# Staging slots, key copies from two queues and a bounce of reciprocals in a one-core transformer layer

### What does this kernel compute?

```python
q = (x @ Wq + bq)                       # 32 heads of 16
k, v = (x @ Wk + bk), (x @ Wv + bv)     # 8 heads of 16, each shared by 4 query heads
scores = einsum('bhqd,bhkd->bhqk', q, k) / sqrt(16) + causal_mask
out = softmax(scores) @ v @ Wo + bo
x = layernorm(x + out)
gate, up = (x / 128) @ w_gate.T, (x / 128) @ w_up.T          # 1376 wide, ternary weights
inter = trunc(clip(silu(gate) * up * 128, -128, 127))
x = layernorm(x + trunc(clip(inter @ w_down.T * 128, -128, 127)))
```

### What does the change do?

It does the following.
- **Own slots.** The first four staged chunks get a slot each, in memory that attention outputs use later; `slot_free` waits only from the seventh staged chunk on.
- **Order of chunks and loads.** Up front are now K, Q block 3, V, then Q block 0 and Q block 1. The weights of the first three lie side by side, so each first load is 128x384 and the second 128x384 (before: 128x256 in two blocks, then 128x384 and 128x128). PE multiplies these three chunks input chunk by input chunk. Query heads are worked on in the order of blocks 3, 0, 1, 2.
- **K copies from two queues.** Of the first K chunk only the half of the heads that goes first is needed at the start. Its four copies of the high part are issued on ACT, the two of the low part on SP. The second half's six follow on SP, after the first Q chunk. Half 1's K copies are issued in four portions, at passes 6 to 9.
- **Reciprocals of one row per head.** For output chunks 0 to 4 SP copies one row of sums per head, laid out as 128x32 (`sums`). DVE takes the reciprocal of that (`invert_sums`), one pass earlier than before. SP then writes it to a DRAM tensor, waits until it is there, and reads it back repeated 16 times into `o_sum` (`spread_inverse`). DVE multiplies two passes later than before. Chunks 5 to 7 keep the full reciprocal.
- **Late loads in pieces.** Wo in four pieces, x by tokens in four, the two weight tiles at different passes, from pass 22 to 30.

The diff, cut to its core:

```diff
-    K, V = 0, 2
-    COLUMN = (D, 0, D + P, P, 2 * P, 3 * P)
-    QCHUNK = (1, 3, 4, 5)
-
-    SEQ = [(0, 0), (0, 1), (0, 2), (0, 3), (0, 4), (0, 5), (1, 0), (1, 2), (1, 1), (1, 3), (1, 4), (1, 5)]
+
+    K, V = 4, 5
+    Q_ORDER = (3, 0, 1, 2)
+    COLUMN = tuple(P * q for q in Q_ORDER) + (D, D + P)
+
+    SEQ = [(0, K), (0, 0), (0, V), (0, 1), (0, 2), (0, 3), (1, K), (1, V), (1, 0), (1, 1), (1, 2), (1, 3)]
     STACKED = [e for e in SEQ if e[1] != V]
     UPFRONT = 5
 
...
-    V_AT = 8
+    V_AT = 9
     PROJECT_AT = {32: 0, 33: 1, 34: 2, 35: 3}
-    WO_AT = range(23, 27)
-    BO_AT = range(27, 31)
-    GU_AT = range(30, 32)
+    X2_AT = 2
+    WO_AT = range(24, 28)
+    BO_AT = range(28, 32)
+    GU_AT = range(31, 33)
+
+    BOUNCED = 5
 
     def chunk_bank(e):
         return {0: 3, 1: 4, 2: 5, 3: 6}.get(e, 7)
 
+    def out_chunk(ch):
+
+        return ch // 4, Q_ORDER[ch % 4]
+
+    def inverse_at(ch):
+
+        return UNIT * ch + UNIT - 1 + LAGV + 2
+
     def o_at(ch):
 
-        return UNIT * ch + UNIT - 1 + LAGV + 3
+        return inverse_at(ch) + (3 if ch < BOUNCED else 1)
...
+        sums = keep("sums", [P, 2, 32], F32)
+        inverse_sums = nc.dram_tensor("inverse_sums", [BOUNCED, H // 4, HALF], F32, kind="Internal").ap()
...
+        first_hi = tile("first_hi", [P, 4, HALF], F32R, r_o0)
+        first_lo = tile("first_lo", [P, 4, HALF], F32R, r_o0 + 8 * KB)
...
+        def high_part(n):
+            return first_hi[:, n, :] if n < 4 else t_hi[:, n % 2, :]
+
+        def low_part(n):
+            return first_lo[:, n, :] if n < 4 else t_lo[:, n % 2, :]
+
         def slot_free(engine, n):
 
-            if n >= 2:
+            if n >= 6:
                 half, m = STACKED[n - 2]
...
+        W4 = 4 * HD
+
+        def stack_keys(engine, n, gh, rs):
+
+            half = STACKED[n][0]
+            rows = slice(W4 * gh, W4 * gh + W4)
+            for r in rs:
+                if r == 1:
+                    engine.wait_ge(chunk_lo, n + 1)
+                else:
+                    engine.wait_ge(chunk_hi, n + 1)
+                src = (low_part(n) if r == 1 else high_part(n))[rows]
+                for a in range(2):
+                    engine.dma_start(KT[half][W4 * a + r:W4 * a + W4:4, a, 4 * gh:4 * gh + 4, :].bitcast(F32),
+                                     src.bitcast(F32)).then_inc(k_in[gh], 16)
...
             for c in range(C):
-
-                sp.dma_start(column_blocks(w_raw[:, c, :], slice(0, 5, 4)),
-                             column_blocks(w_qkv[c * P:(c + 1) * P, :], slice(0, 5, 4))).then_inc(w_in[c], 16)
+                sp.dma_start(w_raw[:, c, 3 * P:QKV], w_qkv[c * P:(c + 1) * P, 3 * P:QKV]).then_inc(w_in[c], 16)
...
-                sp.dma_start(w_raw[:, c, P:D], w_qkv[c * P:(c + 1) * P, P:D]).then_inc(w2_in[c], 16)
-                sp.dma_start(w_raw[:, c, D + P:QKV], w_qkv[c * P:(c + 1) * P, D + P:QKV]).then_inc(w2_in[c], 16)
+                sp.dma_start(w_raw[:, c, 0:3 * P], w_qkv[c * P:(c + 1) * P, 0:3 * P]).then_inc(w2_in[c], 16)
...
-                sp.dma_start(o_sum[rows, ch % 2, :], o_cols[1:P:2, group % 2, :]).then_inc(o_in[ch % 2][gi], 16)
+                if ch < BOUNCED:
+
+                    sp.dma_start(sums[rows, ch % 2, :], o_cols[1:P:32, group % 2, :]).then_inc(o_in[ch % 2][gi], 16)
+                else:
+                    sp.dma_start(o_sum[rows, ch % 2, :], o_cols[1:P:2, group % 2, :]).then_inc(o_in[ch % 2][gi], 16)
+
+            def spread_inverse(ch):
+
+                sp.wait_ge(sum_inv, ch + 1)
+                sp.dma_start(inverse_sums[ch], sums[:, ch % 2, :]).then_inc(inverse_out, 16)
+                sp.wait_ge(inverse_out, 16 * (ch + 1))
+                sp.dma_start(o_sum[:, ch % 2, :], inverse_sums[ch].unsqueeze(1).to_broadcast([H // 4, HD, HALF])).then_inc(inverse_in, 16)
+
+            def load_wo(c):
+                sp.dma_start(wo_raw[:, c, :], w_o[c * P:(c + 1) * P, :]).then_inc(wo_in[c], 16)
+
+            def load_x1(k):
+                sp.dma_start(x1[:, 2 * k:2 * k + 2, :],
+                             x_tok[2 * k * P:2 * (k + 1) * P, :].rearrange("(t p) d -> p t d", p=P)).then_inc(x1_in[k], 16)
 
             def weights(t, slot):
                 sp.dma_start(gu_raw[:, slot], w_gate_up[t]).then_inc(raw_in[slot], 16)
                 sp.dma_start(wd_raw[:, slot], w_down[t]).then_inc(raw_in[slot], 16)
 
             key_ones(0)
-            stack_k(0, 0)
-            stack_q(1)
-            stack_k(0, 1)
+            stack_q(1, (0, 1))
+            stack_keys(sp, 0, 1, (1,))
+            stack_q(1, (2,))
+            stack_keys(sp, 0, 0, (0, 2, 1))
             stack_q(2)
             stack_q(3)
...
-                        stack_k(n, 1)
-                    else:
+                    if STACKED[n][1] != K:
                         stack_q(n)
+                if 6 <= i <= 9:
+
+                    stack_keys(sp, 5, *((1, (0, 2)), (1, (1,)), (0, (0, 2)), (0, (1,)))[i - 6])
                 if i - LAGV >= 2 and (i - LAGV) % 2 == 0:
                     outputs((i - LAGV) // 2 - 1)
-                if i == 23:
-                    sp.wait_ge(acc_done, len(SEQ))
-                    sp.dma_start(wo_raw[:, :, :], w_o.rearrange("(c p) n -> p c n", p=P)).then_inc(wo_in, 16)
+                for ch in range(BOUNCED):
+                    if i == inverse_at(ch) + 1:
+                        spread_inverse(ch)
+                if i == 22:
                     sp.wait_ge(st_done, 3 * HSTEPS)
                     sp.dma_start(bo_rows[:, :], b_o.partition_broadcast(P)).then_inc(bo_in, 16)
-                    sp.dma_start(x1[:, :, :], x_tok.rearrange("(t p) d -> p t d", p=P)).then_inc(x1_in, 16)
-                if i == 26:
-                    weights(0, 0)
-                    weights(1, 1)
+                if i in (23, 24):
+                    sp.wait_ge(acc_done, len(SEQ))
+                    load_wo(2 * (i - 23))
+                    load_wo(2 * (i - 23) + 1)
+                if i in (25, 26):
+                    load_x1(i - 25)
+                if i in (27, 28):
+                    weights(i - 27, i - 27)
+                if i in (29, 30):
+                    load_x1(i - 27)
...
-                    if e == 2:
-                        pe.wait_ge(w_hi, 2 * (C + c + 1))
-                        pe.wait_ge(w_lo, 2 * (C + c + 1))
+                    if e == 3:
+                        pe.wait_ge(w_hi, 3 * C + c + 1)
+                        pe.wait_ge(w_lo, 3 * C + c + 1)
...
             for c in range(C):
-                pe.wait_ge(w_hi, 2 * (c + 1))
-                pe.wait_ge(w_lo, 2 * (c + 1))
+                pe.wait_ge(w_hi, 3 * (c + 1))
+                pe.wait_ge(w_lo, 3 * (c + 1))
                 pe.wait_ge(x_hi, c + 1)
                 pe.wait_ge(x_lo, c + 1)
-                products(0, c)
-                products(1, c)
-            chunk(2)
+                for e in range(3):
+                    products(e, c)
...
-            for e in range(UPFRONT):
+            high(0)
+            high(1)
+            act.wait_ge(kt_zero, 1)
+            stack_keys(act, 0, 1, (0, 2))
+            for e in range(2, UPFRONT):
                 high(e)
...
+                dve.wait_ge(w_hi, 3 * (c + 1))
                 nc.vector.tensor_tensor(wl[:, c, D:D + P], by_d(w_raw, c), wh[:, c, D:D + P].bitcast(F32),
                                         ALU.subtract).then_inc(w_lo, 1)
-                nc.vector.tensor_tensor(wl[:, c, 0:P], by_parity(w_raw, c, 0, P), wh[:, c, 0:P].bitcast(F32),
+                nc.vector.tensor_tensor(wl[:, c, 3 * P:D], by_parity(w_raw, c, 3 * P, D), wh[:, c, 3 * P:D].bitcast(F32),
+                                        ALU.subtract).then_inc(w_lo, 1)
+                nc.vector.tensor_tensor(wl[:, c, D + P:QKV], w_raw[:, c, D + P:QKV], wh[:, c, D + P:QKV].bitcast(F32),
                                         ALU.subtract).then_inc(w_lo, 1)
...
-            def normalise_o(ch):
+            def invert_sums(ch):
                 par = ch % 2
                 for gi in range(2):
                     dve.wait_ge(o_in[par][gi], 32 * (ch // 2 + 1))
-                nc.vector.reciprocal(o_sum[:, par, :], o_sum[:, par, :]).then_inc(sum_inv, 1)
-                dve.wait_ge(sum_inv, ch + 1)
+                s = sums if ch < BOUNCED else o_sum
+                nc.vector.reciprocal(s[:, par, :], s[:, par, :]).then_inc(sum_inv, 1)
+
+            def normalise_o(ch):
+                par = ch % 2
+                if ch < BOUNCED:
+                    dve.wait_ge(inverse_in, 16 * (ch + 1))
+                else:
+                    dve.wait_ge(sum_inv, ch + 1)
                 nc.vector.tensor_tensor(o_raw[:, par, :], o_raw[:, par, :], o_sum[:, par, :], ALU.mult).then_inc(o_norm, 1)
...
                 for ch in range(2 * C - 1):
+                    if i == inverse_at(ch):
+                        invert_sums(ch)
```

128 lines of the change are left out of this document (57 added, 71 removed).

### What did one profiled run look like?

The page is one execution under the profiler, slowest core; times in us unless marked ns, Lnnn a source line. Parts: engine busy times, 40 slices in busy tenths (PEclk is TensorE's granted clock), DMA queues, the critical chain, the costliest instruction groups (busy, mean ns, idle before and its releaser), DMA issues.

```text
span 368.6 us, 5291 instructions
## 1 busy us (share of the span) xinstructions
PE 328.7 (89%) x1896; PEld 248.6 (67%) x1896; DVE 219.7 (60%) x382; ACT 149.2 (40%) x280; POOL 129.7 (35%) x96
## 2 busy tenths in 40 slices
PE   7875799997979777799898899999999999999992
PEld 3553476665647444567577778888888888888882
DVE  5706758458595937937668683453354354357666
ACT  6701235554544635574612363332343342133332
POOL 9800673223242636593406307223444322000000
PEclk9995999998999988999999999999999999999997
DMA  6774214312223991100100402222210200001112
GB/s 182 245 230 177 85 34 155 119 65 86 79 73 134 304 292 38 48 34 29 59 28 2 171 0 87 85 85 85 85 52 34 85 1 0 1 2 57 45 42 85
DMA packets 18781, 32.27 MB, mean 88 GB/s; under 512 B 3016, under 2 KB 5576, under 8 KB 18760
## 3 DMA queue, kind: packets, MB, share of 16 engines
q1 hardware_dynamic: 18184, 30.94, 24.9%
q10 hardware_dynamic: 576, 1.05, 0.9%
...
## 4 chain that ended last, share of the span: by engine, by line
PE 62%; DVE 14%; SPq 8%; DMA 6%; POOL 4%; ACT 3%; issue 3%; DVEq 0%; ACTq 0%; POOLq 0%
PE bank L482 61%; DVE o_sum L951 6%; DMA o_sum<-o_cols 4%; SPq L298 4%; POOL KT L454 2%; DVE neg_max L927 2%; DVE neg_max L935 2%; POOL xT_lo L412 1%; DVE o_raw L953 1%; DMA KT<-chunk_lo 1%; DMA wqkv_raw<-w_qkv 1%; SPq L273 1%; DVE x1T_lo L973 1%; DMA QT<-max_rows 1%; PE bank L563 1%
## 5 line engine op out<-in xcount | busy, mean ns | idle before, releaser
L482 PE MATMUL bank<-x1T_hi,gate_up_hi 128*128 128x512 f32 x176 | 68.6, 390 | 2.0 <-DVE x1T_lo L973 2.0
L482 PE MATMUL bank<-x1T_lo,gate_up_hi 128*128 128x512 f32 x176 | 68.5, 389 | 0.0
L482 PE MATMUL bank<-x1T_hi,gate_up_lo 128*128 128x512 f32 x176 | 68.5, 389 | 0.0
L761 ACT ACTIVATE probs<-bank 128x512 f32<-128x512 f32 x96 | 50.4, 599 | 26.1 <-PE bank L482 26.0
L418 POOL TENSOR_SCALAR_AFFINE_SELECT probs<-probs 128x1024 f32<-128x1024 f32 x32 | 35.1, 1095 | 50.6 <-ACT probs L761 50.5
L440 POOL TENSOR_TENSOR gate_up_lo<-gate_up_raw,gate_up_hi 128x1024 fp32r<-128x1024 f32 x11 | 27.3, 2479 | 65.9 <-ACT gate_up_hi L782 65.9
L1025 DVE TENSOR_TENSOR val<-silu_g,bank 128x512 f32<-128x512 f32 x22 | 15.1, 687 | 54.6 <-PE bank L482 53.6
L482 PE MATMUL bank<-later_keys,identity_bf 128*128 128x256 bf16 (+1 forms) x96 | 31.6, 329 | 17.0 <-DVE neg_max L927 16.6
L482 PE MATMUL bank<-KT,QT 128*128 128x512 f32 (+1 forms) x128 | 41.5, 426 | 1.7 <-DVE neg_max L935 1.7
L935 DVE TENSOR_REDUCE neg_max<-bank 128x2 f32<-128x512 f32 x64 | 40.9, 679 | 0.0
L482 PEld LDWEIGHTS bank<-x1T_hi,gate_up_hi 128*128 128x128 f32 x176 | 33.0, 188 | 9.1 <-issue 2.2
...
## 6 DMA issues: line engine op xcount, KB each, us to landing
...
QT<-chunk_hi SPq DMA_DIRECT2D x16, 256.0 KB
w_down_raw<-w_down SPq DMA_DIRECT2D x11, 256.0 KB, 3.6
KT<-chunk_hi SPq DMA_DIRECT2D x16, 128.0 KB, 2.6
QT<-chunk_lo SPq DMA_DIRECT2D x8, 256.0 KB
o_raw<-o_cols SPq DMA_DIRECT2D x16, 128.0 KB, 2.8
o_sum<-o_cols SPq DMA_DIRECT2D x16, 128.0 KB, 2.9
...
```

What stands on the lines that cost most here:

```text
L482: return nc.tensor.matmul(out, lhsT, rhs, start=start, stop=stop, skip_group_check=shared)
L761: nc.scalar.activation(dst, src, ACT.Exp, scale=SCALE).then_inc(exp_done, 1)
```

### How fast was the old version?

| | us |
|---|---|
| runs: median (lowest, highest) | 370.35 (368.98, 370.83) |
| profiled execution, as timed | 370.55 |
| its span in the trace | 368.6 |
| TensorE busy | 328.7 (89%) |
| VectorE busy | 219.7 (60%) |
| ScalarE busy | 149.2 (40%) |
| GpSimd busy | 129.7 (35%) |

### What happened to the run time?

The kernel now needs 6.0% less time.

The changed kernel takes 348.73 us (median of 4 runs, 347.82 to 350.06), the kernel before, run beside it, 370.59: a ratio of 0.940, 95% interval 0.933 to 0.947. That is faster and inside the range of 336 to 352, but 6.7 us above the 342 forecast. The profiled execution took 347.82 us, 22.7 less than that of before where the sum said 28.7. So 6.0 us are missing, and the experiments show besides that most of its largest term does not need the cause that it gave.

The account below looks back on a forecast made before the run. TensorE, busy 89% of 368.6 us, was taken as the bound, with idle and low-clock stretches to recover. 9.5 + 0.3 + 12.6 + 5.2 + 2.3 - 0.4 - 0.8 = 28.7 us off 370.55 gave 342 us, range 336 to 352.

Parts of the forecast that it names:

- The start, 9.5 + 0.3: Before step 2: four own slots end a staging wait, 9.5 us; K copies no longer block a maxima transfer, 0.3 us.
- The reciprocals, 12.6 + 5.2: Chunks 0 to 4: five TensorE waits on maxima go, 12.6 us; slow next steps and half-clock stretches, 5.2 us.
- Removed: 3.34 us each: VectorE, chunks 0 to 4: the full reciprocal of 3.34 us gives way to a 128x32 one estimated at 0.35 us.
- it stands one step earlier: VectorE, chunks 0 to 4: the short reciprocal moves one step earlier; no gain of its own was counted.
- The bounce, 6.1 us: Write to DRAM and repeated read: 6.1 us with empty queues, up to 14; 7 to 8 among the late loads.
- The load stall, 2.3 us: Late loads in pieces: the maxima transfer no longer holds TensorE behind the 2 MB of x, 2.3 us gained.
- 0.8 us: Loss at step 25: its reciprocal finds the sums of group 7 late, because SP waits for the bounce's write.
- nothing: Chunk 4's late bounce costs no time: step 32 has no maxima left, and the next residual add waits for a projection anyway.
- Rival (a): The bounce takes the reciprocals' place in chunks 2 to 4: 349 us in the middle, 352 at the far end; chance 0.20.
- (b): The start gains only half, 5 us instead of 9.5: 346.5 us; chance 0.10.
- (c): Slots freed but VectorE not: the product waits as long as the reciprocal did, in five chunks: 358.5 us; chance 0.06.
- (d): Slower: the product, ahead of the next maxima, waits for bounces over 12.8 us; 376 us at 14; chance 0.04.

Follow-up runs that it names:

- u2: The changed kernel with two staging slots again, its other parts kept: 356.24 us.
- u3: The changed kernel with the four high K copies of the start issued by SP ahead of its five others, none by ScalarE: 348.38 us.
- b1: The kernel before, with each chunk's full 128x512 reciprocal one pass earlier and the product left in place: 370.37 us against 371.13, ratio 0.997.
- b2: The kernel before, with the full reciprocal one pass earlier and the late loads in the changed kernel's pieces and passes: 362.23 us, ratio 0.976.
- u1: The changed kernel without the bounce: all eight output chunks take the full reciprocal, in the pass of the short one: 351.82 us, ratio 0.950.
- v1: The changed kernel with the bounce for chunks 3 and 4 alone; chunks 0 to 2 take the full reciprocal, the product one pass later: 349.92 us.
- u4: The changed kernel with Wo, x and the two weight tiles loaded as before, Wo and x in one transfer each: 351.50 us.
- e2: The changed kernel with ScalarE's and POOL's split of Wo one pass later, the loads where they were: 346.91 us.
- c1: The changed kernel with Wo's split one pass later, and the weight tiles, the second half of x and the weights' split moved to passes 31 to 36: 345.01 us.
- c2: c1 with the reciprocals of chunks 5 and 6 back in the pass of their product, as before the change: 343.48 us, ratio 0.925.

### Why was the prediction right and wrong, by its steps?

**The start, 9.5 + 0.3: right in size, and the slots are the cause.** 9.9 us by step 12, and u2 loses them all. Step 2 began at 28.90 us (28.8 said), the clock stayed full. The reading behind that was loose: before, the clock fell at 26.8 us, 1.6 us into the 6.85 of idling and not at their end. Inside the start one step missed: SP's copies did not hide behind TensorE's own order by 0.9 us; they ended last, at 23.13, with TensorE idle for 1.05. TensorE was done 0.9 us earlier than worked out, so the two errors cancelled. So did two more: step 1 began at about 24.5 us instead of 25.1, and it and chunk 5 then took 4.4 us instead of 3.7. That the start came out to 0.1 us is luck. ScalarE's four issues, which the prediction counted as the price of the second queue, bought nothing (u3). The Trainium skill, "DMA: Bandwidth & Descriptors", section Rules for kernel authors, says that spreading transfers over issuing engines saves issue time and no bandwidth. Here it did not save issue time either: SP's five issues ended at 20.84 us with ScalarE's help, its nine at 20.61 without (u3).

**The reciprocals, 12.6 + 5.2: the waits went, but most of that does not need the short reciprocal.** The failed step is "Removed: 3.34 us each". It gave the whole gain to the shorter operation and priced "it stands one step earlier" at nothing. In steps 12 to 24, 9.5 us were gained. The earlier place alone gives 6.4 of them (b1, b2), as a Q chunk of TensorE lies beside the 3.35 us; the short reciprocal with its bounce gives the other 3.2 (u1, v1 against after). This split holds in this order: no run has the short reciprocal in the old pass, so what it would give alone stays open. The Q chunk of those passes stands in the prediction, but as slack for the bounce, not as cover for the reciprocal. Only in passes 25 and 29, without a Q chunk, is the shortness needed to avoid the long stalls. Going by medians, the steps add up in this order: place 0 (370.4), pieces 8 (362.2), slots and new start 10.4 (351.8), bounce 3.1 (348.7).

**The bounce, 6.1 us: right for chunks 0 to 2.** 5.5 to 5.7 us from the write's issue to the product, whose waits of 0.58, 0.44 and 0.68 us TensorE does not feel. Chunk 0's write, read and product:

```profile
74.29 0.46 SPq L371 DMA_DIRECT2D inverse_sums<-sums  x1
...
76.15 0.66 SPq L373 DMA_DIRECT2D o_sum<-inverse_sums  x1
...
79.91 0.88 DVE L1011 TENSOR_TENSOR o_raw<-o_raw,o_sum 128x512 f32<-128x512 f32 x1 [0.58 <-DMA o_sum<-inverse_sums]
```

The 0.4 us of idle TensorE for chunk 2 did not come. The spread read took 3.7 to 3.9 us from its issue to the product, where the sum has 3.5. By the rule on engines per copy that the prediction takes from the Trainium skill, "DMA: Bandwidth & Descriptors", section Rules for kernel authors, it would be 4.3, an estimate (3.5 and its 0.8); the measured time lies between the two and doesn't settle it, and nothing hung on it.

**The load stall, 2.3 us: the step failed by looking at one transfer only.** The maxima transfer no longer holds TensorE, as said (u4 shows 7.97 us without the pieces). In part this wait is only hidden behind others, as 2.17 us of it are there in e2, 1.22 in c1 and 1.25 in c2. And three others waited behind loads: Wo itself (2.68 us, and 2.11 of TensorE), the sums of groups 7 and 9 (2.80 and 2.12 us), and chunk 4's write (5.2 us). "0.8 us" for the sums of group 7 named the wrong victim: e2 shows TensorE hardly waits for them (0.44 us), and that ScalarE's wait on Wo, in order ahead of the probabilities, cost about half of the 2.11 or a little more. SP's wait in its queue, which the prediction had listed with "bo, wo" behind it, is what made Wo late.

**Chunk 4: "nothing" failed.** Its product waited 4.29 us, 0.63 of them TensorE's, and its late read held back the outputs of group 11. **Chunk 5 had no term at all**, though the order shows its full reciprocal one pass earlier, ahead of a residual add: 2.04 us, by c2 the place's fault. **The clock**: 5.2 took for granted that no new stall would slow it; two stretches cost up to 1.7 each.

Of the missing 6.0 us, c2 shows 5.2 in the stages where these steps lie: against after it is 2.6 shorter in steps 24 to 31 and 2.6 behind them. Up to 1.7 of the latter are the half-clock stretch at 189 us, which c2 does not have and which its edits do not explain. Rival (a) was put at 349, about the measured time, and is wrong all the same: only chunk 4's product waited long. Nor do its prices make 349: three times 2 to 3 us and two times 1.45 on top of 341.9 are 350.8 to 353.8, or 1.2 less if the sum's 0.4 and 0.8 are part of them. (b), (c) and (d) did not happen.
